# A two-layer graph network: linear attention with outputs placed in the next pair, first weights loaded in the phase before, other piece places in the performer

**Trace summary.** The page is one execution under the profiler, slowest core; times in us unless marked ns, Lnnn a source line. Parts: engine busy times, 40 slices in busy tenths (PEclk is TensorE's granted clock), DMA queues, the critical chain, the costliest instruction groups (busy, mean ns, idle before and its releaser), DMA issues. The chain is left out here.

```text
span 4237.3 us, 62668 instructions
## 1 busy us (share of the span) xinstructions
PE 3678.7 (87%) x22862; PEld 3257.9 (77%) x22862; DVE 2176.5 (51%) x4499; ACT 1620.0 (38%) x3210; POOL 308.4 (7%) x226
## 2 busy tenths in 40 slices
PE   5779798689999396989989869999869999999998
PEld 2367688689999395967766766666669999999998
DVE  7799323376766655233343534444554555545553
ACT  7442222266665441033343314443423333343332
POOL 1035000200000000100000000000032000000000
PEclk9989899899999696999999789999879999999999
DMA  3033210322220101110000120000174444454542
GB/s 129 1 126 131 100 54 11 122 55 95 91 73 25 74 1 63 66 44 12 11 11 0 69 89 23 12 12 1 49 186 151 149 158 143 163 162 149 167 154 81
DMA packets 114863, 340.38 MB, mean 80 GB/s; under 512 B 39751, under 2 KB 65120, under 8 KB 99325
## 3 DMA queue, kind: packets, MB, share of 16 engines
q1 hardware_dynamic: 104602, 322.39, 21.7%
q0 software_dynamic: 10080, 15.58, 2.1%
HBM read 271.80 MB, written 69.80 MB: 81 GB/s over the span
## 5 line engine op out<-in xcount | busy, mean ns | idle before, releaser
L149 PE MATMUL psC<-experts_xT_hi,experts_fc_hi 128*128 128x312 f32 x1152 | 356.2, 309 | 14.4 <-DVE experts_xT_lo L3089 14.4
L149 PE MATMUL psC<-experts_xT_lo,experts_fc_hi 128*128 128x312 f32 x1152 | 354.8, 308 | 0.0
L149 PE MATMUL psC<-experts_xT_hi,experts_fc_lo 128*128 128x312 f32 x1152 | 354.4, 308 | 0.0
L3060 DVE TENSOR_TENSOR experts_pr_lo<-experts_raw,experts_pr_hi 128x1536 fp32r<-128x1536 f32 x96 | 168.8, 1758 | 247.4 <-ACT experts_pr_hi L3013 247.4
L3013 ACT CAST experts_pr_hi<-experts_raw 128x1536 fp32r<-128x1536 f32 x96 | 141.9, 1478 | 286.0 <-PE psB L149 286.0
L149 PEld LDWEIGHTS psC<-experts_xT_hi,experts_fc_hi 128*128 128x128 f32 x1152 | 218.6, 190 | 16.1 <-DVE experts_xT_lo L3089 16.1
L3019 ACT ACTIVATE experts_h<-psC 128x312 f32<-128x312 f32 x192 | 81.9, 431 | 362.5 <-PE psC L149 362.5
L149 PEld LDWEIGHTS psC<-experts_xT_hi,experts_fc_lo 128*128 128x128 f32 x1152 | 219.1, 190 | 0.0
L149 PEld LDWEIGHTS psC<-experts_xT_lo,experts_fc_hi 128*128 128x128 f32 x1152 | 218.5, 190 | 0.0
L3060 DVE TENSOR_TENSOR experts_fc_lo<-experts_raw,experts_fc_hi 128x1536 fp32r<-128x1536 f32 x96 | 168.8, 1758 | 64.5 <-ACT experts_fc_hi L3010 61.4
L149 PE MATMUL psA<-gat_e_hi,gat_h_hi 125*128 125x250 f32 x600 | 168.6, 281 | 26.9 <-DVE gat_e_lo L1600 26.9
(11 more groups left out here) (583 smaller groups left out, 10816.6 us busy)
## 6 DMA issues: line engine op xcount, KB each, us to landing
experts_raw<-in_experts SPq DMA_DIRECT2D x96, 1536.0 KB, 6.6
gat_at<-AT_saved SPq DMA_DIRECT2D x20, 610.4 KB
h_hi_saved<-heads_h_hi SPq DMA_DIRECT2D x20, 500.0 KB
h_lo_saved<-heads_h_lo SPq DMA_DIRECT2D x20, 500.0 KB
gat_h_hi<-h_hi_saved SPq DMA_DIRECT2D x16, 625.0 KB
gat_h_lo<-h_lo_saved SPq DMA_DIRECT2D x16, 625.0 KB
x<-in_x SPq DMA_DIRECT2D x20, 375.0 KB
xbuf<-adj_zeros SPq DMA_DIRECT2D x24, 312.0 KB
```

The source lines that it names most:

```text
L149: mm = pe.matmul(out, a[k][x], b[k][y], start=(first and k == 0 and m == 0), stop=(last and k == n - 1 and m == 2))
L3060: dve.tensor_tensor(out, full, high.bitcast(F32), ALU.subtract).then_inc(ready, 1)
```

**Timings so far.**

| what | value |
|---|---|
| median of 3 runs | 4236.22 us (4230.67 to 4252.87) |
| profiled execution, its own time | 4239.0 us |
| its span | 4237.3 us |
| mean granted clock of TensorE | 0.932 |
| TensorE busy | 3678.7 us, 87% of the span |
| VectorE busy | 2176.5 us, 51% |
| ScalarE busy | 1620.0 us, 38% |
| DMA | 340.38 MB, mean 80 GB/s |

**Computes.**

```python
# layer 0: linear attention (N = 1250, H = 12, DH = 64)
q = elu(xn @ Wq) + 1;  k = elu(xn @ Wk) + 1;  v = xn @ Wv
kv = einsum('hnd,hne->hde', k, v);  ksum = k.sum(over nodes)
out = (q @ kv) / (q @ ksum + 1e-6)            # then @ proj + bias
# layer 1: performer (M = 256 random features)
qp = ratio * (exp(norm*q @ proj.T - diag_q - max_of_row)  + 1e-4)
kp = ratio * (exp(norm*k @ proj.T - diag_k - max_of_head) + 1e-4)
out = (qp @ (kp.T @ v)) / (qp @ kp.sum(over nodes))   # then @ Wo
# layer 1, feed-forward part: causal softmax attention, then a mixture of 8 experts
```

**Patch.** In linear attention the loop over pairs is unrolled. The outputs of pair i-1 are computed behind the k and v products of pair i, tile by tile; their transposes follow behind tiles 5 and 9 and within `acc`. `qT` has two buffers. The weight parts are split into one set for q and one for k and v: the next pair's q weights are cast within the tile loop, those of k and v at the end of it. The next raw weights are loaded ahead of the moves for the graph phase, no longer behind them.

The first raw weights of linear attention, the performer and causal attention are loaded in the phase before each (`moves`). In the performer the first products no longer wait for `made` and `p_in`, the pieces have other places, and GpSimd makes the squares of q before the copy of q.

```diff
 class SplitWeights:
+    def load_all(self, sp):
+        if self.there:
+            sp.sem_inc(self.loaded, 16)
+        else:
+            self.load(sp, 0)
+        with sp.Fori(1, PAIRS) as i:
+            self.load(sp, i)
...
-def linear_attention_phase(p, yT, moves=()):
+def linear_attention_phase(p, yT, raw, moves=()):
-        w = SplitWeights(f, lambda i: p.d["qkv0"][bass.ds(i, 1), :, :], 384)
-        qT, q_relu = f.sb("qT", [128, N]), f.sb("q_relu", [128, N])
+        wq = [f.sb(f"wq_{s}", [128, KC, 128], F32R) for s in ("hi", "lo")]
+        wkv = [f.sb(f"wkv_{s}", [128, KC, 256], F32R) for s in ("hi", "lo")]
+        qT, q_relu = f.sb("qT", [128, 2, N]), f.sb("q_relu", [128, 500])
-        wide = f.ring("wide", [0, 1, 2], ["act"] * 6)
+        wide = f.ring("wide", [0, 1], ["act"] * 3)
+        turned = f.ring("turned", [2], ["act"] * 3)
...
+            for i in range(PAIRS):                      # TensorE
+                for g, (t0, n) in enumerate(GROUPS):
+                    ...                                 # q products
                 for t in range(NT):
                     kv.acquire(pe, i, t)
+                    ...                                 # k and v products
+                    if i:
+                        output(i - 1, t)
+                        if t in (5, 9):
+                            turn(i - 1, t // 9)
                 acc.acquire(pe, i, 0)
                 for t in range(NT):
+                    if i and t == NT - 1:
+                        turn(i - 1, 2)
                     pe.wait_ge(k_ready, i * NT + t + 1)
-                    kv.await_emptied(pe, i, t)
                     mm = pe.matmul(acc.bank(0)[:, 0:130], k[:, t, :], v1[:, t, 0:130],
                                    start=(t == 0), stop=(t == NT - 1))
...
+                    if i and t in (6, 9):               # ScalarE, in the tile loop
+                        copy_out(i - 1, t // 3 - 2)
+                    if t == QT and i + 1 < PAIRS:
+                        high(i + 1, wq, slice(0, 128), wq_hi)
+                if i + 1 < PAIRS:
+                    high(i + 1, wkv, slice(128, 384), wkv_hi)
...
+                    if i:                               # VectorE, in the tile loop
+                        result(i - 1, t)
+                    if t == QT + 1 and i + 1 < PAIRS:
+                        low(i + 1, wq, slice(0, 128), wq_hi, wq_lo)
...
+                if i + 1 < PAIRS:                       # VectorE, behind the state
+                    low(i + 1, wkv, slice(128, 384), wkv_hi, wkv_lo)
...
 def performer_phase
-        places = [5, 7, 9, 10, 10, 11, 13, 15, 17, 20, 20, 20, 22, 24, 26, 28, 30, 32]
+        places = [6, 8, 10, 11, 12, 13, 14, 15, 16, 17, 18, 19, 20, 20, 22, 24, 28, 31]
...
+                pool.tensor_tensor(squares[:, 0, :], next_T[:, 0, :], next_T[:, 0, :], ALU.mult).then_inc(q_squared, 1)
                 pool.tensor_copy(qkT[:, 0, :], next_T[:, 0, :]).then_inc(q_copied, 1)
-                pool.tensor_tensor(squares[:, 0, :], next_T[:, 0, :], next_T[:, 0, :], ALU.mult).then_inc(q_squared, 1)
...
+            for u, blocks in pieces:
+                piece(0, u, blocks)
             pe.wait_ge(made, 4)
             pe.wait_ge(p_in, 16)
-            for u, blocks in pieces:
-                piece(0, u, blocks)
...
 def gcn_phase                                           # likewise in gat1_heads and projection_norms
+            for to, source in moves:
+                sp.dma_start(to, source).then_inc(moved, 16)
+            sp.wait_ge(moved, 16 * len(moves))
...
+        pair_raw = hold("lin_w_raw", [128, KC, 384])
+        gat1_heads_phase(p, w1, h_saved, al_saved, rows_saved, moves=first_pair(pair_raw, "qkv0"))
```

More of the change, by code:

```diff
@@ L161, with __init__ @@
 class SplitWeights:
-    def __init__(self, f, source, width):
-        self.source = source
-        self.raw = f.sb("w_raw", [128, KC, width])
+    def __init__(self, f, source, width, raw=None):
+        self.source, self.there = source, raw is not None
+        self.raw = raw if self.there else f.sb("w_raw", [128, KC, width])
         self.parts = [f.sb(s, [128, KC, width], F32R) for s in ("w_hi", "w_lo")]
         self.loaded, self.hi_ready, self.lo_ready = (f.sem(s) for s in ("w_loaded", "w_hi_ready", "w_lo_ready"))
+    def load_all(self, sp):
[5 more added lines that the diff above has]
+            self.load(sp, i)
     def load(self, sp, i):
@@ L727, in linear_attention_phase @@
         y = f.sb("y", [TP, NT, 128])
-        q_ready, k_ready, state_ready = (f.sem(s) for s in ("q_ready", "k_ready", "state_ready"))
+        w_loaded, wq_hi, wq_lo, wkv_hi, wkv_lo = (f.sem(s) for s in ("w_loaded", "wq_hi", "wq_lo", "wkv_hi", "wkv_lo"))
+        q_ready, k_ready = f.sem("q_ready"), f.sem("k_ready")
         dve_step, made, moved = f.sem("dve_step"), f.sem("made"), f.sem("moved")
-        wide = f.ring("wide", [0, 1, 2], ["act"] * 6)
+        wide = f.ring("wide", [0, 1], ["act"] * 3)
+        turned = f.ring("turned", [2], ["act"] * 3)
         kv = f.ring("kv", [3, 4], ["act"] * NT)
@@ L735, in linear_attention_phase @@
         block = f.block()
+        QT = NT // 2
         @block.sync
         def _(sp):
-            w.load(sp, 0)
             for i in range(1, PAIRS):
+                sp.wait_ge(wkv_lo, i * KC)
+                sp.dma_start(raw[:], p.d["qkv0"][i, :, :].rearrange("p (k n) -> p k n", k=KC)).then_inc(w_loaded, 16)
                 for to, source in moves[(i - 1) * 4:i * 4]:
                     sp.dma_start(to, source).then_inc(moved, 16)
-                w.load(sp, i)
-            if moves:
-                sp.wait_ge(moved, 16 * len(moves))
+            sp.wait_ge(moved, 16 * len(moves))
         @block.gpsimd
@@ L759, in _, with output, turn @@
         def _(pe):
-            pe.wait_ge(made, 6)
-            with pe.Fori(0, PAIRS) as i:
+            def output(i, t):
+                out.acquire(pe, i, t)
+                if t == 0:
+                    pe.wait_ge(q_ready, i * 3 + 3)
+                    acc.await_emptied(pe, i, 0)
+                pe.matmul(out.bank(t)[0:TP, 0:130], qT[:, i % 2, tile_cols(t)], state[:, 0:130],
+                          start=True, stop=True).then_inc(out.filled, 1)
+            def turn(i, g):
+                t0, n = GROUPS[g]
+                out.await_emptied(pe, i, t0 + n - 1)
+                turned.acquire(pe, i, g)
+                for j in range(n):
+                    mm = pe.transpose(turned.bank(g)[:, tile_cols(j)], y[:, t0 + j, :], p.ident[0:TP, 0:TP])
+                mm.then_inc(turned.filled, 1)
@@ L762, in _ @@
+            for i in range(PAIRS):
                 for g, (t0, n) in enumerate(GROUPS):
                     wide.acquire(pe, i, g)
-                    w.product(pe, i, wide.bank(g)[:, 0:n * TP], w.cols(0, 128), p.xs(t0, n), first_use=(g == 0)
-                              ).then_inc(wide.filled, 1)
+                    x = p.xs(t0, n)
+                    for c in range(KC):
+                        if g == 0:
+                            pe.wait_ge(wq_lo, i * KC + c + 1)
+                        mm = split_product(pe, wide.bank(g)[:, 0:n * TP], [[w[:, c, :] for w in wq]], [x(c)],
+                                           first=(c == 0), last=(c == KC - 1))
+                    mm.then_inc(wide.filled, 1)
@@ L766, in _ @@
                 for t in range(NT):
                     kv.acquire(pe, i, t)
-                    w.product(pe, i, kv.bank(t)[0:TP, 0:256], p.xs(t), w.cols(128, 384)).then_inc(kv.filled, 1)
+                    x = p.xs(t)
+                    for c in range(KC):
+                        if t == 0:
+                            pe.wait_ge(wkv_lo, i * KC + c + 1)
+                        mm = split_product(pe, kv.bank(t)[0:TP, 0:256], [x(c)], [[w[:, c, :] for w in wkv]],
+                                           first=(c == 0), last=(c == KC - 1))
@@ L769, in _ @@
+                    mm.then_inc(kv.filled, 1)
+                    if i:
+                        output(i - 1, t)
+                        if t in (5, 9):
+                            turn(i - 1, t // 9)
                 acc.acquire(pe, i, 0)
                 for t in range(NT):
+                    if i and t == NT - 1:
+                        turn(i - 1, 2)
                     pe.wait_ge(k_ready, i * NT + t + 1)
-                    kv.await_emptied(pe, i, t)
                     mm = pe.matmul(acc.bank(0)[:, 0:130], k[:, t, :], v1[:, t, 0:130],
@@ L775, in _ @@
                 mm.then_inc(acc.filled, 1)
[L776 to L787, removed]
+            for t in range(NT):
+                output(PAIRS - 1, t)
@@ L789, in _, with high, copy_out @@
+            for g in range(3):
+                turn(PAIRS - 1, g)
         @block.scalar
         def _(act):
+            def high(i, parts, cols, ready):
+                act.wait_ge(w_loaded, i * 16)
+                for c in range(KC):
```

(115 more changed lines are left out.)

**Outcome.** The kernel now needs 2.3% less time.

| what | before | after |
|---|---|---|
| median of 4 runs | 4235.45 us (4230.67 to 4252.87) | 4140.48 us (4137.65 to 4154.23) |
| ratio, 95% interval | | 0.9772 (0.9748 to 0.9796) |
| span of the profiled execution | 4237.3 us | 4138.2 us |
| mean granted clock of TensorE | 0.932 | 0.939 |
| TensorE busy | 3678.7 us, 87% | 3638.7 us, 88% |

A forecast was written before the change was run, and what follows sets the result against it. TensorE was taken to set the end of all three phases. Savings of 47 us in linear attention, 21 from first weights and 15 in the performer summed to 83 us, giving 4153 us, between 4125 and 4182.

The forecast's parts named there:

- 47 us in linear attention: Linear attention: a pair falls to 38.1 us, 9.5 less; five pairs have a successor, so 47 us.
- The output chain hides behind the products: Linear attention: of 14.4 us behind a pair's products, TensorE keeps sum 2.4, outputs about 2.4, transposes 2.0.
- The low clock goes with it: Linear attention: the next pair's first ten products step at 0.42 us, later ones 0.23, costing some 1.9 us.
- Three phases give 21 us from loads ahead: Starts of three attention phases: the first weights' load, 5.9 us, with its start about 7, goes from each.
- The performer gives 15 us: Performer: pieces fill about half of 23.2 us exponential waits, squares first takes perhaps a third of 16.3; counted 15.
- the denser performer keeps the high clock: Performer: if, being denser, it also keeps the high clock, the kernel takes about 4125 us.
- The way to end slower: Linear attention: TensorE gets the low clock over two thirds of 188 us, adding about 125, 4278 us; slower: 0.02.

**Why the prediction was right in sum, and where its terms were off.**

The forecast was 4153 us, 4125 to 4182, from 47 us in linear attention, 21 from the first weights and 15 in the performer. Measured were 4140.48 us, 95 us less than before. The main cause is linear attention, where VectorE's chain for the outputs no longer stands between one pair's products and the next: its stretch from the first product to the next phase's fell from 291.7 to 239.2 us, and with its outputs alone put back behind each pair's own sum the stretch took 293.7 us and the kernel 4193.61 us. The second cause is the performer, from 573.5 to 541.5 us. The weights loaded ahead gave the least, some 14 us by the stretches; with the loads alone put back the kernel took 4157.42 us, 17 more.

**The output chain hides behind the products: right.** The prediction took 14.4 us behind a pair's products, and held that only the sum, outputs and transposes would stay on TensorE. With the change a pair takes 37.1 us where 38.1 was forecast, since outputs and transposes mixed into the products took 3.1 us where the sum had over 4 for the two. A pair took 48.2 us on average before, and not the 47.6 of the one that was read. The last pair has no successor to hide its outputs behind, and behind its sum's start it is 19.8 us to the next phase's first product where it was 17.7: its transposes have one bank now and wait twice for the copy, 1.5 us in all. It also carries the outputs of the pair ahead of it, so that it takes 54.5 us in all and not 50.9; the prediction had no term for this. Not run is whether the hidden outputs would give as much without the weights cast ahead.

**The low clock goes with it: right, and what it falls on is now shown.** The prediction counted 1.9 us a pair without saying what the clock fell for. It is not the 3.0 us wait for weights. With weights cast ahead and outputs in the tail that wait is gone, yet the clock was 0.63 over the tail, whose waits are all under 0.8 us, and 13 products ran at the low level. In the kernel before, the clock was at the low level 3 us before that wait began. In both it fell while TensorE was at the outputs, small matmuls with waits of 0.2 to 0.6 us for VectorE between them. The Trainium skill (TensorE: Matmul & The Clock Gate, "A second HAM failure mode: psum-queue depth-cycling") describes micro-idles between groups of matmuls that make the clock swing between its two levels, and these traces agree. With the outputs among the products the clock was 1.00 over the next q products. Whether it was the pauses or the small size of the matmuls was not separated.

**Three phases give 21 us from loads ahead: too high, and wrong for causal attention.** The prediction took the load's duration, about 7 us, as what each start would save. The waits ahead of the first products fell by 3.3, 5.9 and 3.0 us between the two traces (18.0 to 14.7, 14.2 to 8.3, 20.6 to 17.6), 12 us in all, and with the loads alone put back they were 19.8, 14.0 and 20.2 us. It had read 18.0 and 14.2 us as the longest waits at phase starts; causal attention's was 20.6. There the low weights come earlier now, and then the mask ends the wait: GpSimd writes it at the phase's start, and TensorE waits for `made` ahead of its first product. What was gained there was also lost before. In the projection ahead, the 1.18 MB of weights went through the queue between the tiles of x, whose fetches VectorE then waited for 13.0 us and not 6.6 (8.9 with the loads put back), and the stretch from that projection's first product to causal attention's stayed at 102.7 us (102.8 before, 102.5 with the loads put back). The transfers of that projection move in these slices, 2.5 us each, of the kernel after; the weights are the second peak:

```profile
DMA  9633333333333336943333333333333333333331
GB/s 326 246 114 131 129 128 130 131 130 136 128 130 133 129 129 170 385 168 129 129 139 120 120 128 131 130 129 136 130 131 130 129 129 133 130 130 129 129 133 55
```

The tiles of 125 rows run at 130 GB/s with a third of the engines busy, the weights at up to 385 GB/s. The Trainium skill (DMA: Bandwidth & Descriptors, "Why a DMA increments its semaphore by 16 and not by 1") says that a transfer takes the largest number of engines up to 16 that divides its slowest dimension on both sides; by that rule it is 5 for 125 rows and 16 for 128. The shares here, 0.3 and 0.9, agree.

Something was gained that the prediction did not name: from the projection behind linear attention to the performer the kernel took 11.0 us less, of which only 5.9 are the performer's own wait. With the loads alone put back the 11 us were back too (1071.2 us, and 1070.8 before, against 1059.7 to 1062.1 in six profiles with loads ahead). Some 3 to 4 us of it are an earlier start of the graph phase behind that projection; the cause stays open.

**The performer gives 15 us: too low, this term was mis-sized.** The prediction had half of 23.2 us of waits for exponentials and a third of 16.3 us for the squares go. The first fell to 6.0 us, the second to 7.8. With the old places of the next pair's pieces alone put back the waits for exponentials were 22.9 us; with GpSimd's copy of q ahead of the squares alone put back the waits for squares were 16.7; with both put back, TensorE's idle time in the performer was 60.9 us as before the change, against 35.1. That is some 25 us. The rest of the 32 is busy time. With both undone the kernel took 4182.69 us against 4139.99 beside it. The prediction had this busy time only at the low end of its range (4125 us if the denser performer keeps the high clock), and these traces show only in part where it comes from. With the squares ahead of the copy it was 497.7 to 511.0 us in five profiles, with the copy first 509.4 to 516.3 in three, the kernel before among them, so the two sets overlap. The clock in the 12 us behind the first four waits for squares was 0.57 to 0.86 with the copy first, where these waits are 2.5 to 3.7 us, and 0.72 to 1.00 with squares first, where they are 0.9 to 1.8. It does not follow the single wait: three waits of 3.2 us had 0.59, 0.72 and 0.86 behind them, and waits of 1.3 us 1.00 and 0.72. That a shorter wait gives back clock is therefore likely on average, and not shown for any one wait.

**The way to end slower did not come.** A denser TensorE was not granted less clock: over the stretch of linear attention it rose from 0.89 to 0.96.

That the sum came within 12 us of the time is in part luck, as its errors had opposite signs: the loads gave some 7 us less than forecast, the performer 17 more and linear attention 5 more.

**What to carry to other kernels.**

A chain of small matmuls paced by another engine cost more than its waits here: the clock fell in it, and the large products that followed paid for that. Put such a chain between large products whose operands are ready, and give it a buffer of its own. Before loading ahead, ask which wait ends last once the load is gone, and what shares the queue with it where it now runs; a load of about 6 us shortened three starts by 3, 6 and 3 us, and the last 3 were lost again in the phase ahead. Where the next unit's work fills gaps, spread it one piece to each step of the slowest chain, and order an assisting engine by what the busiest one waits for first.

**What the runs showed of the hardware that was not expected.**

- With the outputs in linear attention's tail TensorE worked 8.4 of 10.8 us, with no wait over 0.8 us, and the granted clock was 0.63. The following products stayed at the low level for 12 or 13 matmuls of 500 columns; in the kernel before it was 8 to 10.
- The same wait has not the same cost each time. In two profiles of the changed kernel, the clock in the 12 us behind the second to fourth wait for the squares was 0.86, 0.72 and 0.72 (waits of 1.2 to 1.8 us) and 1.00 three times (0.9 to 1.3 us), and the performer took 541.5 and 533.9 us.
- The first phases, which the change does not touch but for one load, put the first product of linear attention anywhere from 456.3 to 464.1 us in the seven other profiles, and at 469.1 us in the one with the loads put back.
